# Expert tiles of a mixture of experts: the way down as three products of 256 columns and one evacuation

**Profiler page.** The page is one execution under the profiler, slowest core; times in us unless marked ns, Lnnn a source line. Parts: engine busy times, 40 slices in busy tenths (PEclk is TensorE's granted clock), DMA queues, the critical chain, the costliest instruction groups (busy, mean ns, idle before and its releaser), DMA issues. The chain is left out here.

```text
span 1825.1 us, 28196 instructions
## 1 busy us (share of the span) xinstructions
PE 1580.3 (87%) x9622; PEld 1300.8 (71%) x9622; DVE 935.4 (51%) x2002; ACT 587.9 (32%) x1252; POOL 513.4 (28%) x433
## 2 busy tenths in 40 slices
PE   2589999999998799999999996143489999999997
PEld 1577877777775688888888885143478888888886
DVE  6576577567651554564465434444434444444443
ACT  0024444444455222331233122222033333333333
POOL 4323212221200202220222121333923333333332
PEclk9789999999999899999999998555689999999999
DMA  1545335325410411011101100772012222222222
GB/s 64 102 98 100 65 59 101 87 41 97 90 23 13 164 35 47 12 57 57 46 11 57 35 24 8 257 233 101 0 30 36 41 36 37 40 36 41 37 37 29
DMA packets 83227, 113.34 MB, mean 62 GB/s; under 512 B 9152, under 2 KB 60096, under 8 KB 83120
## 3 DMA queue, kind: packets, MB, share of 16 engines
q1 hardware_dynamic: 67952, 85.92, 18.5%
q0 software_dynamic: 15168, 25.96, 7.5%
HBM read 68.69 MB, written 42.60 MB: 61 GB/s over the span
## 5 line engine op out<-in xcount | busy, mean ns | idle before, releaser
L1775 PE MATMUL ps<-W,xT 128*128 x1206 | 319.3, 400 | 1.1 <-DVE xT L1852 1.1
L528 DVE TENSOR_REDUCE negm<-ps 128x1 f32<-128x512 f32 (+3 forms) x384 | 220.7, 598 | 112.1 <-PE ps L356 110.4
L450 ACT ACTIVATE prob<-ps 128x512 f32<-128x512 f32 x320 | 189.3, 600 | 226.2 <-PE ps L383 223.1
L1775 PEld LDWEIGHTS ps<-W,xT 128*128 128x128 f32 x1206 | 213.6, 189 | 43.0 <-issue 1.4
L1863 DVE TENSOR_TENSOR room<-room,ps 128x256 f32<-128x256 f32 x201 | 84.8, 422 | 227.0 <-ACT room L1833 227.0
L353 PE MATMUL ps<-kp,qs 128*128 128x512 f32 (+3 forms) x512 | 166.9, 372 | 26.1 <-DMA kp<-qk_scratch 15.6
L1753 POOL DMA_INDIRECT out<-room,idx x67 | 106.3, 1587 | 295.4 <-DVE room L1874 295.4
L1795 PE MATMUL ps<-W,hT 128*128 x402 | 165.3, 435 | 0.1
L1833 ACT ACTIVATE room<-ps 128x256 f32<-128x256 f32 x201 | 77.1, 383 | 242.5 <-PE ps L1775 242.5
L353 PEld LDWEIGHTS ps<-kp,qs 128*128 128x128 f32 x512 | 93.9, 199 | 83.8 <-issue 48.3
L377 PE MATMUL ps<-qs,kp 128*128 128x512 f32 (+3 forms) x512 | 137.8, 332 | 1.5 <-DMA qs<-negT 1.5
(11 more groups left out here) (258 smaller groups left out, 3526.2 us busy)
## 6 DMA issues: line engine op xcount, KB each, us to landing
qk_scratch<-qk SPq DMA_DIRECT2D x24, 512.0 KB, 2.8
qs<-qk_scratch SPq DMA_DIRECT2D x96, 128.0 KB
staged<-in_L_ffn_w SPq DMA_DIRECT2D x12, 768.0 KB, 6.4
kp<-qk_scratch SPq DMA_DIRECT2D x96, 64.0 KB
x_sb<-in_L_attn_x POOLq DMA_DIRECT2D x8, 512.0 KB, 6.2
y_scratch<-y SPq DMA_DIRECT2D x8, 512.0 KB, 6.1
xn<-in_L_attn_x POOLq DMA_DIRECT2D x8, 512.0 KB, 4.4
r<-y_scratch SPq DMA_DIRECT2D x8, 512.0 KB, 3.9
```

The source lines that it names most:

```text
L450: nc.scalar.activation(o, w, ACT.Exp, scale=HD ** -0.5).then_inc(exp_done, 1)
L528: nc.vector.tensor_reduce(dst, src, AX, ALU.max, negate=True).then_inc(max_evac, 1)
L1775: last = nc.tensor.matmul(ps[:, HB + s % 3, :], l, r, start=(n == 0), stop=(n == 5))
```

**Timings so far.**

| what | value |
| --- | --- |
| profiled execution, time and span | 1826.89 us, 1825.1 us |
| busy over the span: PE, DVE, ACT, POOL | 87%, 51%, 32%, 28% |
| busy from 1500 to 1600 us: PE, PEld, DVE, ACT, POOL | 100.00, 83.41, 44.55, 39.06, 36.24 us |
| granted clock from 1500 to 1600 us | 1.00 |
| L1775 PE, hidden products | x1206, 319.3 us, mean 400 ns |
| L1795 PE, way down, 512 columns | x402, 165.3 us, mean 435 ns |
| L1796 PE, way down, 256 columns | x402, 112.4 us, mean 280 ns |
| L1845 ACT, scales the right half | x67, 31.8 us, mean 475 ns |
| L1874 DVE, adds the left half | x67, 32.4 us, mean 484 ns |

**Reference program.**

```python
xn = _layernorm(x)                       # x: 8 x 512 x 256, float32
x + linear_attention(xn) + ffn(xn)

def ffn(x):                              # causal softmax attention, then the experts
    x = x + _attention(_rmsnorm(x, g1), wq, wk, wv, wo)
    return x + _moe(_rmsnorm(x, g2), gate, w1, w2, w3)

def _moe(x, gate, w1, w2, w3):           # 4 experts, 2 of them for each token
    probs = softmax(x @ gate)
    w, idx = top_k(probs, 2);  w = w / sum(w)
    comb = the two weights of each token in the columns of its experts
    for e in range(4):
        h = silu(x @ w1[e]) * (x @ w3[e])            # 256 -> 768
        out = out + comb[:, e:e+1] * (h @ w2[e])     # 768 -> 256
```

**Patch.** The low parts of the down weights go to tensors of their own. A step's way down is six products of 256 columns (the helper `mm3`, twice) in place of four. With half the pitch, the weights need an offset of their own, `eoff2`, which VectorE makes and the sequencer reads once a tile. The bank's left half holds the whole sum, and ScalarE takes it out with the row's weight; VectorE's part of that is gone.

```diff
-        W2 = [sb(f"W2_{m}", [P, NE * CW], F32R) for m in range(NM)]
+        W2 = [[sb(f"W2_{h}{m}", [P, NE * D], F32R) for m in range(NM)] for h in range(2)]
...
+        eoff2 = room[:, 3, 0:TILES].bitcast(mybir.dt.int32)
...
-                    last = nc.scalar.copy(W2[m][:, e * CW:e * CW + D], staged[:, k, m * D:(m + 1) * D])
+                    last = nc.scalar.copy(W2[0][m][:, e * D:(e + 1) * D], staged[:, k, m * D:(m + 1) * D])
...
-            nc.vector.tensor_scalar(eoff[:], ef[:], float(CW), None, ALU.mult).then_inc(eoff_ready, 1)
+            nc.vector.tensor_scalar(eoff[:], ef[:], float(CW), None, ALU.mult)
+            nc.vector.tensor_scalar(eoff2, ef[:], float(D), None, ALU.mult).then_inc(eoff_ready, 1)
...
-                w = W2[2 * c + m]
-                nc.tensor.matmul(ps[:, YB + i % 2, :], hh, w[:, bass.DynSlice(off, CW)], start=(c == 0 and m == 0), stop=False)
-                last = nc.tensor.matmul(ps[:, YB + i % 2, 0:D], hl, w[:, bass.DynSlice(off, D)], start=False,
-                                        stop=(c == NC - 1 and m == 1))
+                wh, wl = (W2[h][2 * c + m][:, bass.DynSlice(off, D)] for h in range(2))
+                last = mm3(nc, ps[:, YB + i % 2, 0:D], hh, hl, wh, wl, c == 0 and m == 0, c == NC - 1 and m == 1)
...
-            off = {}
+            off, off2 = {}, {}
...
+                        off2[i] = pe.value_load(eoff2[0:1, i:i + 1], min_val=0, max_val=(NE - 1) * D)
...
-                    pe_down(pe, s - 2, off[(s - 2) // NC])
+                    pe_down(pe, s - 2, off2[(s - 2) // NC])
...
-                    if t >= 2:
-                        act.wait_ge(yo_ready, t - 1)
-                    nc.scalar.activation(yw[t % 2], ps[:, YB + t % 2, D:2 * D], ACT.Copy,
-                                         scale=wts[:, t:t + 1]).then_inc(y_half, 1)
+                    if t >= NY:
+                        act.wait_ge(added, 16 * (t - NY + 1))
+                    nc.scalar.activation(yo[t % NY], ps[:, YB + t % 2, 0:D], ACT.Copy,
+                                         scale=wts[:, t:t + 1]).then_inc(yo_ready, 1)
...
-                if c == 1 and i >= 1:
-                    t = i - 1
-                    dve.wait_ge(y_half, t + 1)
-                    if t >= NY:
-                        dve.wait_ge(added, 16 * (t - NY + 1))
-                    nc.vector.scalar_tensor_tensor(out=yo[t % NY], in0=ps[:, YB + t % 2, 0:D], scalar=wts[:, t:t + 1],
-                                                   in1=yw[t % 2], op0=ALU.mult, op1=ALU.add).then_inc(yo_ready, 1)
```

More of the change, by code:

```diff
@@ L1431, in experts @@
         h32 = [room2[:, at + i * D:at + (i + 1) * D] for i in range(2)]
-        at += 2 * D
-        yw = [room2[:, at + i * D:at + (i + 1) * D] for i in range(2)]
         at += 2 * D
@@ L1487, in experts @@
         y_used = sem("y3_used")
-        y_half = sem("y3_half")
         yo_ready = sem("yo_ready")
@@ L1531, in pool_low @@
             for m in range(NM):
-                last = nc.gpsimd.tensor_tensor(W2[m][:, e * CW + D:(e + 1) * CW], staged[:, 2, m * D:(m + 1) * D],
-                                               W2[m][:, e * CW:e * CW + D].bitcast(F32), ALU.subtract)
+                last = nc.gpsimd.tensor_tensor(W2[1][m][:, e * D:(e + 1) * D], staged[:, 2, m * D:(m + 1) * D],
+                                               W2[0][m][:, e * D:(e + 1) * D].bitcast(F32), ALU.subtract)
             last.then_inc(w_split[2], 1)
```

**Forecast.** The prediction took the tensor engine to bound the expert tiles: 1826.9 us before, plus 5.0 for weight loads, less 0.5 at the end, gives 1831.4 us, 8 in 10 between 1825.6 and 1838.5.

**Outcome.** Run time went up by 1.1%.

The kernel after took 1847.14 us (median of 4 runs, 1846.14 to 1848.95), the kernel before 1826.87 us beside it. The ratio is 1.0113, 95% interval 1.0096 to 1.0131: 20 us more, outside the range that was forecast. The profiled execution took 1848.95 us, its span 1847.0 us.

The account below looks back on a forecast made before the run.

Parts of the forecast that it names:

- only the tensor engine's own time counts in the expert tiles: Expert tiles, about 1335 to 1816 us: tensor engine busy 100.00 of 100 us, so only its time counts.
- the second read is hidden like the first: Tensor engine's sequencer, each tile: a second offset read is probably hidden, adding no time; otherwise the time goes up further.
- the new products and the new read can be priced apart from each other: Expert tiles, not stated outright: the sum gave products' weight loads 5.0 us and the second offset read nothing.
- weight loads under 256 columns cost 5 us: Way down: six loads replace four, each under 256 columns; 0.025 us more a step, about 5 us over 201 steps.
- the end is 0.5 us shorter: Last tile, between last products and last store: removing the vector engine's 0.48 us gives 0.5 us back, once.
- The direction, slower: Whole kernel: 1831.4 us after against 1826.9; slower by over 0.2% was given chance 0.53.

**Why the prediction was wrong.**

The main cause of the slowdown is the second offset that the tensor engine's sequencer reads right behind the first at each tile. With the second read gone, and everything else of the change kept, the kernel took 1826.95 us (1.0007 of before, 0.9997 to 1.0016); with both reads kept and the second moved one step later, 1826.3 us (1.0006). So the 20 us of the change are those two reads in a row.

- **That only the tensor engine's own time counts in the expert tiles: true of the kernel before, not of the kernel after.** Before, the engine was busy 100 of 100 us. After, at each tile's edge, it stood waiting for its sequencer: from 1500 to 1600 us, at the same granted clock of 1.00, it did 594 products, where the same products with the second read a step later came to 617.

- **That the second read is hidden like the first: this is the step that failed.** The forecast gave no time to it, and said only that the time would go up further if it showed. One read occupies the sequencer for about 0.7 us: before, it begins at 1505.2 and the first instruction of the hidden products comes at 1505.9. The tensor engine has work for 1.42 us from that start (the next weight load is wanted at 1506.62), so half of this lead was already used. After, two reads last from 1499.6 to 1501.0, the lead is 1.22 us, and the weight load wanted at 1500.82 came at 1501.07. At the next tile's edge, where both losses were read, 0.20 us went ahead of the hidden products and 0.09 between the first and the second of them. Over 67 tiles that is 19 us; the stage as a whole grew by 21.4 us (498.4 less 477.0, from the first hidden product to the last), of which 1.3 are left when the second read is gone. The numbers for the lead lay in the trace of before, in the records of the sequencer, which show when a read starts; the forecast looked only at the engine.

  The Trainium skill ("Perfetto Trace Analysis", section "Sequencer Loop") says that a sequencer pushes an engine's instructions into a queue and carries out control instructions itself. This trace agrees: the products ahead of the reads in the program went on starting until 1500.82, while the reads ran from 1499.6 to 1501.0.

- **That the new products and the new read can be priced apart from each other: wrong, though never said.** The second read put alone into the kernel before cost 6.4 us (ratio 1.0035, 1.0024 to 1.0047) or 0.08 us a tile in the stage; in the changed kernel it costs 0.30 (20.1 us of stage, 498.4 less 478.3, over 67 tiles). The lead there is shorter, 1.22 us instead of 1.40, and it goes with the products, not with the read: with the six products and one read it was 1.21 us (read begun at 1504.8, load wanted at 1506.01). By the starts, eight products had yet to begin when the read began in the old kernel, and nine in the changed one; but two of 512 columns and two of 256 had become six of 256. An estimate, not tried by itself: the lead is about the same number of products, and shorter products make it shorter in time.

- **That weight loads under 256 columns cost 5 us: too large.** The forecast took 0.025 us a step from a chain elsewhere whose products start 0.12 us apart, rounded to the hundredth. With one read, the stage grew by 1.3 us over 201 steps, 0.0065 us a step, and the whole kernel took 1.0007 of the time before (0.9997 to 1.0016). That the loads cause even this is not shown. Its six products start 0.118 us apart (1507.85 to 1508.44 for five), half of the old 0.23 being 0.115.

  The Trainium skill ("TensorE: Matmul & The Clock Gate", section "LDWEIGHTS (loading the stationary operand)") gives a load's time as its columns over 1.2, in ns; for 128 columns that is an estimate of 107 ns, just under the pace of products of 256. The trace agrees as to the pace: where a load could not hide, the next began 0.11 us later (1502.67 and 1502.78 in the kernel after), though the record of one load lasts 0.19 us.

- **That the end is 0.5 us shorter: held.** From the last product's start to the store it was 1.58 us (1815.55 to 1817.13), and is 1.07 (1838.05 to 1839.12).

- **The direction, slower, was right by luck.** The forecast laid it to the weight loads, and what is left of the 20 us without the second read is about 1; with that read one step later the time was that of the kernel before, within 0.2%.

**What to carry to other kernels.**

A sequencer's read of a value, or any work of its own, is free only up to the lead that it has over its engine; so read the lead off the trace (from the start of the read to the moment the next instruction is wanted) before adding to it, even where the read before costs nothing. Spread such reads over the steps, or give two tensors the same pitch so that one offset serves both: here either one brought the 20 us back. And replacing long instructions by more short ones shortened the lead too (1.40 to 1.22 us): the short products alone cost next to nothing, but with them the second read cost about three times what it cost alone.

**What the hardware showed that was not expected.**

- One read of an offset by the tensor engine's sequencer lasts about 0.7 us: 0.30 us the load, 0.15 us register work, 0.02 us the check of its bounds, and the gaps between them. Once the lead is spent, the next one shows in full: a third read right behind the two lengthened the stage of the expert tiles by 42.4 us (540.8 less 498.4), 0.63 us a tile.
- The sequencer's lead over the engine at the tile's edge, where it was read, was 1.40 to 1.42 us with the old products and 1.21 to 1.23 with the new ones, and a stall at one tile did not add to the next: in the kernel after the weight load waited 0.24 us at 1366.87 and still 0.21 us at 1806.38.
- Offset sums in the sequencer's registers, 32 ns each and hundreds in the stage, cost nothing that shows: in the changed kernel with one read a tile they are still there, and the tensor engine was busy 100 of 100 us.
